# Block numbers of the next turn carried in registers across the edge loops of a four-layer graph network, and ring slots given free at the start of each loop's preamble

**Trace summary.** The page is one execution under the profiler, slowest core; times in us unless marked ns, Lnnn a source line. Parts: engine busy times, 40 slices in busy tenths (PEclk is TensorE's granted clock), DMA queues, the critical chain, the costliest instruction groups (busy, mean ns, idle before and its releaser), DMA issues. The chain is left out here.

```text
span 3965.7 us, 59714 instructions
## 1 busy us (share of the span) xinstructions
PE 2791.1 (70%) x13639; PEld 1620.5 (41%) x13639; DVE 2931.2 (74%) x6788; ACT 935.8 (24%) x2734; POOL 2591.3 (65%) x2675
## 2 busy tenths in 40 slices
PE   5446789999998899599999977799999730000007
PEld 4336432222222688455555544455555420000004
DVE  7897548888887333289999977599999766666664
ACT  0001112222221232244444422122222120000004
POOL 0487567777766477677777747577777437777772
PEclk8555789999999899799999989899999865555558
DMA  4477347777766433377777732588877414444440
GB/s 196 142 255 242 104 124 212 204 204 201 203 197 172 79 71 70 75 211 212 211 210 211 202 69 77 168 237 239 233 231 234 114 59 108 108 108 108 108 105 33
DMA packets 429951, 629.44 MB, mean 159 GB/s; under 512 B 254237, under 2 KB 290690, under 8 KB 428688
## 3 DMA queue, kind: packets, MB, share of 16 engines
q0 software_dynamic: 168064, 505.00, 45.0%
q1 hardware_dynamic: 253328, 94.89, 9.7%
q10 hardware_dynamic: 8448, 28.18, 2.2%
HBM read 549.08 MB, written 78.40 MB: 158 GB/s over the span
## 5 line engine op out<-in xcount | busy, mean ns | idle before, releaser
L1274 POOL DMA_INDIRECT edge_ring<-tab,edge_rec x480 | 470.6, 980 | 199.9 <-issue 129.4
L2298 POOL DMA_INDIRECT state<-tab,edge_rec x480 | 454.0, 946 | 157.6 <-issue 145.9
L1937 PE MATMUL edge_psS<-edge_terms,ident 128*128 128x256 f32 x1952 | 474.1, 386 | 54.6 <-DVE edge_psS L1981 54.6
L1937 PEld LDWEIGHTS edge_psS<-edge_terms,ident 128*128 128x128 f32 x1952 | 361.1, 192 | 237.5 <-DVE edge_psS L1981 191.6
L2470 PE MATMUL gate_psT<-ident,gate_hb 128*128 128x128 f32 x50 | 9.9, 286 | 613.1 <-ACT gate_hb L2431 613.1
L1830 POOL DMA_INDIRECT state<-tab,edge_rec x360 | 340.4, 946 | 127.7 <-issue 104.8
L1830 POOL DMA_INDIRECT state<-tab,edge_feat x360 | 340.5, 946 | 124.5 <-issue 106.6
L1336 PE MATMUL edge_psX<-state,ident 128*128 x720 | 381.2, 639 | 51.8 <-DVE edge_ring L1365 51.5
L1365 DVE TENSOR_TENSOR edge_ring<-edge_psX,edge_ring 128x1024 f32<-128x1024 f32 x240 | 293.9, 1224 | 95.7 <-PE edge_psX L1345 50.0
L1956 PE MATMUL edge_psX<-state,ident 128*128 128x512 f32 x720 | 345.7, 603 | 17.3 <-DMA state<-tab,edge_feat 15.0
L2009 DVE TENSOR_TENSOR edge_prod<-edge_psX,state 128x1024 f32<-128x1024 f32 x240 | 293.9, 1225 | 11.8 <-PE edge_psX L1956 8.8
(11 more groups left out here) (499 smaller groups left out, 6095.7 us busy)
## 6 DMA issues: line engine op xcount, KB each, us to landing
sorted_d<-state SPq DMA_DIRECT2D x8, 2312.0 KB
feat_d<-state SPq DMA_DIRECT2D x32, 528.0 KB, 6.0
edge_feat<-sorted_d SPq DMA_DIRECT2D x116, 136.0 KB
edge_feat<-feat_d SPq DMA_DIRECT2D x113, 132.0 KB
state<-tab,edge_rec POOLq DMA_INDIRECT x840
state<-src_rows ACTq DMA_DIRECT2D x26, 512.0 KB
state<-low_rows ACTq DMA_DIRECT2D x26, 512.0 KB
edge_ring<-tab,edge_rec POOLq DMA_INDIRECT x600
```

Of the source, the lines that this page charges most:

```text
L1274: pool.indirect_dma_start(out=ring[:, k, s, :], out_offset=None, in_=S["tab0"][:, :], in_offset=bass.IndirectOffsetOnAxis(ap=rec[:, k, R_S ...
L1937: last = pe.matmul(so_far, S["ident"][:, :], terms[:, s, :], start=False, stop=(s == QE - 1), skip_group_check=True)
L2298: pool.indirect_dma_start(out=ring[:, k, s, :], out_offset=None, in_=S["tab3"][:, :], in_offset=bass.IndirectOffsetOnAxis(ap=rec[:, k, R_S ...
```

**Starting point.**

| | before |
|---|---|
| time, median of 3 runs | 3966.34 us (3964.24 to 3967.25) |
| the profiled execution: time, span | 3967.49 us, 3965.7 us |
| VectorE busy | 2931.2 us (74% of the span) |
| TensorE busy | 2791.1 us (70%) |
| GpSimd busy | 2591.3 us (65%) |
| ScalarE busy | 935.8 us (24%) |
| layer 0 edge loop, VectorE's first to last addition | 565.4 to 1304.5 us |
| layer 1 edge loop, VectorE's first to last product | 1689.5 to 2295.5 us |
| layer 1, last gather issued | 2274.9 us |
| layer 2 edge loop, first to last product | 2528.0 to 3153.1 us |
| layer 2, last gather issued | 3142.0 us |

**Computes.**

```python
def _L0_gnn_ref(h, edge_index, edge_attr, eW1, ...):       # relu(x @ W1 + b1) summed by dst
    m_in = jnp.concatenate([h[src], h[dst], edge_attr], axis=1)
    m = _mlp(m_in, eW1, eb1, eW2, eb2)
    agg = jax.ops.segment_sum(m, dst, num_segments=h.shape[0])
...
def _L1_gnn_ref(...):                                      # 4 heads; layer 2 is alike with 8
    mod_k = K[src] + 0.2 * rel[:, None, :]
    scores = jnp.einsum('ehd,ehd->eh', Q[dst], mod_k) / D ** 0.5
    ex = jnp.exp(scores - seg_max[dst])
    w = ex / denom[dst]
    agg = jax.ops.segment_sum(w[:, :, None] * V[src], dst, num_segments=N)
...
def _L3_gnn_ref(...):                                      # one head, then a gated cell
    e = jax.nn.leaky_relu(a_src[src] + a_dst[dst], NEG_SLOPE)
    agg = jax.ops.segment_sum(alpha[:, None] * xp[src], dst, num_segments=N)
```

**Change tried.** A register now outlives the turn: the block number of the next turn's first step (`head`), and the number of this turn's last step, which the next turn needs first (`tail`), are read inside the last steps of a turn, and the turn starts with their values. This is done on VectorE and TensorE in layer 0, and on VectorE and ScalarE in layers 1 and 2. VectorE posts the slots free before its preamble (memsets, the wait for the edge weights) instead of behind it, in all four loops. The loads of the edge weights move from SyncE's queue to ScalarE's, and in layer 0 the row group's loads stand behind the first step's. In layer 0, too, a slot is given back behind the next step's first addition instead of at the end of its own step.

```diff
+class Carried:
+
+
+
+    def __init__(self, eng, name):
+        self.eng, self.reg = eng, eng.alloc_register(name)
+
+    def load(self, ap):
+        self.eng.reg_load(self.reg, ap)
+
+    def clear(self):
+        self.eng.reg_mov(self.reg, 0)
+
+    def value(self):
+        return self.eng.snap(self.reg, min_val=0, max_val=NB - 1)
+
...
             def _(sp):
-                for h in range(2):
-                    sp.dma_start(w_edge[h * ED:(h + 1) * ED, :], A["L0_gnn_eW1"][2 * D:2 * D + ED, :]).then_inc(s_w, 16)
...
-                sp.wait_ge(scattered.cleared, 1)
                 with nc.Fori(0, ROW_TURNS, engines=[sp.engine], hint_back_edge=True) as t:
-                    hold(sp, scattered.stored[0], t * (16 * HERE))
-                    scattered.load_group(sp, 0, t)
                     for q in range(AQ):
                         load_kept(t, q)
+                        if q == 0:
+                            sp.wait_ge(scattered.cleared, 1)
+                            hold(sp, scattered.stored[0], t * (16 * HERE))
+                            scattered.load_group(sp, 0, t)
                 with nc.Fori(ROW_TURNS, m, engines=[sp.engine], hint_back_edge=True) as t:
...
+                sp.dma_start(rec[:, 0, :], S["rec_d0"][:, 0, :]).then_inc(s_rec[0], 16)
...
+                for h in range(2):
+                    act.dma_start(w_edge[h * ED:(h + 1) * ED, :], A["L0_gnn_eW1"][2 * D:2 * D + ED, :]).then_inc(s_w, 16)
...
+                head = Carried(pe, "edge0_pe_head")
+                pe.wait_ge(s_rec[0], 16)
+                head.load(rec[0:1, 0, R_BLOCK:R_BLOCK + 1])
                 with nc.Fori(0, n, engines=[pe.engine], hint_back_edge=True) as t:
-                    b = block_of(pe, t, 0)
...
+                            elif h:
+                                hold(pe, s_rec[0], uses(t, AQ, RING_0) * 16)
+                                head.load(rec[0:1, 0, R_BLOCK:R_BLOCK + 1])
...
-                scattered.clear(dve)
-                dve.nop().then_inc(s_xr, 2)
                 for k in range(RING_0):
                     dve.nop().then_inc(s_done[k], 1)
+                dve.nop().then_inc(s_xr, 2)
+                scattered.clear(dve)
                 n = turns(dve)
+                head = Carried(dve, "edge0_dve_head")
+                dve.wait_ge(s_rec[0], 16)
+                head.load(rec[0:1, 0, R_BLOCK:R_BLOCK + 1])
                 with nc.Fori(0, n, engines=[dve.engine], hint_back_edge=True) as t:
                     step = Chain(dve, s_v, t * CH)
-                    b_next = block_of(dve, t, 0)
+                    b_next = head.value()
                     for q in range(AQ):
                         k, b = q % RING_0, b_next
                         for h in range(2):
...
                             both = ring[:, k, 2 * h:2 * h + 2, :]
                             dve.wait_ge(s_x, t * (2 * AQ) + (2 * q + h + 1))
                             dve.tensor_tensor(both, psX[:, 2 * h:2 * h + 2, :], both, ALU.add).then_inc(s_xr, 1)
+                            if h == 0 and q:
+                                dve.nop().then_inc(s_done[(q - 1) % RING_0], 1)
                             if h and q < AQ - 1:
                                 b_next = block_of(dve, t, q + 1)
+                            elif h:
+                                hold(dve, s_rec[0], uses(t, AQ, RING_0) * 16)
+                                head.load(rec[0:1, 0, R_BLOCK:R_BLOCK + 1])
...
-                        dve.nop().then_inc(s_done[k], 1)
+                    dve.nop().then_inc(s_done[k], 1)
...
-                for h in range(2):
-                    if layer == 2:
-                        sp.dma_start(w_edge[h * ED:(h + 1) * ED, :], A["L2_gnn_We"][:, :]).then_inc(s_w, 16)
-                    else:
-                        sp.dma_start(w_edge[h * ED:(h + 1) * ED, :].rearrange("p (i d) -> p i d", i=heads),
-                                     bc(A["L1_gnn_rel_w"][:, :], 1, [ED, heads, hd])).then_inc(s_w, 16)
...
+                tail = Carried(act, f"edge{layer}_act_tail")
...
+                for h in range(2):
+                    if layer == 2:
+                        act.dma_start(w_edge[h * ED:(h + 1) * ED, :], A["L2_gnn_We"][:, :]).then_inc(s_w, 16)
+                    else:
+                        act.dma_start(w_edge[h * ED:(h + 1) * ED, :].rearrange("p (i d) -> p i d", i=heads),
+                                      bc(A["L1_gnn_rel_w"][:, :], 1, [ED, heads, hd])).then_inc(s_w, 16)
...
+                tail.clear()
                 with nc.Fori(0, n, engines=[act.engine], hint_back_edge=True) as t:
-                    b = block_of(RING - 1)
+                    b = tail.value()
...
+                        else:
+                            hold(act, s_rec[RING - 1], uses(t, k, RING) * 16)
+                            tail.load(rec[0:1, RING - 1, BLOCK:BLOCK + 1])
...
+                dve.nop().then_inc(s_terms, 2 * (RING - 1))
                 pre = Chain(dve, s_v)
-                dve.wait_ge(s_w, 32)
                 pre(dve.memset(rec[:, RING - 1, :], 0))
                 pre(dve.memset(ring[RING - 1][:, :, D:D2], 0.0))
                 pre(dve.memset(w[:, 0:QE, :], 0.0))
                 pre(dve.memset(w[:, QE, :], 1.0))
                 pre(dve.memset(terms[:, :, :], 0.0))
+                dve.wait_ge(s_w, 32)
                 if layer == 1:
                     pre(dve.tensor_scalar(w_edge[:, :], w_edge[:, :], 0.2, None, ALU.mult))
                 dve.nop().then_inc(s_wr, 1)
                 dve.nop().then_inc(s_xr, 2)
-                dve.nop().then_inc(s_terms, 2 * (RING - 1))
                 dve.wait_ge(s_open, 1)
                 dve.wait_ge(s_sum, 1)
                 n = turns(dve)
+                tail, head = Carried(dve, f"edge{layer}_dve_tail"), Carried(dve, f"edge{layer}_dve_head")
+                tail.clear()
+                dve.wait_ge(s_rec[0], 16)
+                head.load(rec[0:1, 0, BLOCK:BLOCK + 1])
                 with nc.Fori(0, n, engines=[dve.engine], hint_back_edge=True) as t:
                     step = Chain(dve, s_v, t * CH + PRE)
-                    b_prev, b = block_of(RING - 1), block_of(0, t)
+                    b_prev, b = tail.value(), head.value()
                     for k in range(AQ):
...
-                        b_next = block_of(k + 1, t) if k < AQ - 1 else None
+                        if k < AQ - 2:
+                            b_next = block_of(k + 1, t)
+                        elif k == AQ - 2:
+                            hold(dve, s_rec[RING - 1], uses(t, AQ - 1, RING) * 16)
+                            tail.load(rec[0:1, RING - 1, BLOCK:BLOCK + 1])
+                            b_next = tail.value()
+                        else:
+                            hold(dve, s_rec[0], uses(t, AQ, RING) * 16)
+                            head.load(rec[0:1, 0, BLOCK:BLOCK + 1])
+                            b_next = None
...
+                for k in range(RING - 1):
+                    dve.nop().then_inc(s_done[k], 1)
                 pre = Chain(dve, s_v)
                 pre(dve.memset(rec[:, RING - 1, :], 0))
                 pre(dve.memset(ring[:, RING - 1, :, :], 0.0))
                 pre(dve.memset(wgt[:, 1, 0:QE], 0.0))
                 pre(dve.memset(wgt[:, 1, QE:ROWS], 1.0))
-                for k in range(RING - 1):
-                    dve.nop().then_inc(s_done[k], 1)
```

More of the change, by code:

```diff
@@ L1324, in _ @@
                 n = turns(pe)
+                head = Carried(pe, "edge0_pe_head")
+                pe.wait_ge(s_rec[0], 16)
+                head.load(rec[0:1, 0, R_BLOCK:R_BLOCK + 1])
                 with nc.Fori(0, n, engines=[pe.engine], hint_back_edge=True) as t:
-                    b = block_of(pe, t, 0)
+                    b = head.value()
                     for q in range(AQ):
```

**After the run.** Change in run time: -1.3%.

The changed kernel takes 3914.01 us (median of 4 runs, 3907.36 to 3920.51) beside 3966.8 us before (median of 4 runs, 3964.24 to 3968.54): 52.8 us less, a ratio of 0.9867 with a 95% interval of 0.9849 to 0.9886.

What follows compares the result with a forecast made beforehand. VectorE was taken to pace layers 0 to 2, GpSimd's gathers layer 3 and layer 2's end. Gains of 24, 21, 9 and 2 us sum to 56 us, cut to 50 for gathers: 3916 us, range 3894 to 3940 us.

Steps and rivals of the forecast that it cites:

- The read's price: Turn starts in the attention layers: moving the block-number reads away saves about 1.2 us a turn, 17 us a layer.
- Layer 1: Reads at turn starts 17 us, records leaving with the weights in the opening 4 us: 21 us gained.
- Layer 2: Of its 21 us only 9 us kept, since TensorE already waits 15.0 us for gathers near its end.
- Layer 0: 14 turn starts at 0.9 us each, 12 us; later slot release on at most 120 steps, about 8 us; 24 us in all.
- Openings: Preambles before the edge loops: 4 us gained for each of layers 0 to 2 and 2 us for layer 3.
- The danger named: Later slot release starves layer 0's ring of four: 0.6 us on 120 steps, 72 us lost, 3990 us; chance of slower 0.02.

**Why the prediction was right, and where its terms were off.**

The forecast was 3916 us, 50 us less; measured were 3914.01 us, 52.8 us less. The main cause of the measured gain is that VectorE, which sets the pace of the edge loops of layers 0 to 2, no longer stands still at each turn's start while it reads block numbers into registers. With the registers carried over the turns' ends and nothing else, the kernel took 31.4 us less; with only the slots given free ahead of the preambles and the weights moved to ScalarE's queue, 12.5 us less; with only layer 0's slot released behind the next addition, 7.9 us less. The three add up to 51.8 us, beside 50.0 us for the whole change on the same chip.

The mechanism was right; that the total came within 3 us is partly luck. The four layers were given 24, 21, 9 and 2 us, 56 us together, and the sum was cut to 50 us by judgement. Their loops and openings measured 22.5, 19.5, 9.7 and 0.9 us, 52.6 us together. The 9 us of layer 2 were chosen, not worked out from a row.

- **The read's price.** It was taken as 1.2 us a turn in the attention layers, since ScalarE began its own turn after 0.59 us with its read not yet used. The start fell from 1.79 to 0.48 us, so it was 1.31 us. With one of the two reads left in place the start came after 1.14 us: each read costs 0.65 us, one after the other. On VectorE's sequencer a read is a load of 302 ns, 190 ns of register operations and a check of 23 ns. "DMA: Bandwidth & Descriptors" of the Trainium skill (section "Latency and other measured facts") gives a floor of about 600 ns for a `tensor_load`. The 0.65 us that a whole read costs at a turn's start are near it; the load's own record, 302 ns, is half of it, and there the measurement decides. The 0.48 us that are left at a turn's start contain the loop's branch, whose record on VectorE is 61 ns in the median (55 to 90 ns). "Advanced Engine Details and Errata" of the Trainium skill (section "Control Flow Timing") gives about 108 ns for a compare-and-branch; the trace does not agree. With 210 ns of register operations on the same line, the branch's 61 ns are over half of the 0.48 us; what the rest is, no run here shows.
- **Only VectorE's reads count.** With the registers on VectorE alone the kernel took 34.1 us less than before (ratio 0.9911, interval 0.9894 to 0.9928), which cannot be told from the 31.4 us with all three engines (0.9921, 0.9904 to 0.9937). In layer 0 the trace of the kernel before puts the 1.60 us down to TensorE; the prediction gave 0.9 us of them to VectorE's read all the same. That holds but for the size: with TensorE's program unchanged the median start fell from 1.58 to 0.82 us, so the read cost 0.76 us.
- **Layer 1** was given 21 us (17 for the reads, 4 for the opening) and got 19.5: 14.8 in the loop (606.0 to 591.2 us) and 4.7 in the opening (35.5 to 30.8 us). The loop falls short of 14 x 1.31 = 18.3 us since GpSimd's gathers are nearly as long: the last of them starts 20.6 us ahead of VectorE's last product before, and 8.6 us ahead after. With a quarter of the gathers left out of both kernels the difference of the loops is 18.1 us.
- **Layer 2** was given 9 us and got 9.7: 5.6 in the loop (625.2 to 619.6 us) and 4.1 in the opening. That gathers take back most of the gain was right: with a quarter left out of both kernels the difference is 17.4 us, and with all of them VectorE's waits for TensorE's products and ScalarE's weights grew from 17.9 to 30.2 us within the loop. Why the gathers are late there the prediction did not say, and it is not their number. In the last turn GpSimd waits 14.4 us for records that SyncE loads one by one behind landed edge rows (14.0 us in the kernel before). With the records loaded two steps ahead the loop took 603.0 us, 16.1 us less than the changed kernel's 619.1 us on the same chip, with just as many gathers.
- **Layer 0** was given 24 us: 12 for the reads, 8 for the later release of a slot, 4 for the opening. It got 19.1 us in the loop (739.1 to 720.0 us) and 3.4 us in the opening. The reads were over-sized, 0.76 us a turn or 10.6 us in all. The release was sized well: alone it made the kernel 7.9 us faster, and the short gaps behind the write of a block's sum add up to 23.1 us before and 13.5 us after. Taken out of the changed kernel it cost the loop 14 us, 720.0 to 734.0 us, of which 10 us are these gaps; the rest is in single longer waits and stays open.
- **Openings** were taken as 4 us for each of layers 0 to 2 and measured 3.4, 4.7 and 4.1 us. Layer 3's was taken as 2 us and is 0.5 us. That term was too large: the preamble there is 1.5 us of memsets (3254.85 to 3256.39 us in the kernel before), so little more could be gained. The records did leave 1.3 us sooner behind its start (0.44 us instead of 1.78 us), but the preamble itself started 0.8 us later behind the last table row; why is open.
- **The danger named**, that slots given back later starve layer 0's ring of four at some 0.6 us a step (a price that no row stood behind), did not come: the late release alone made the kernel faster, and GpSimd's gathers stay 16 us ahead of VectorE at the loop's end (1264.4 against 1280.8 us).

**What to carry to other kernels.**

A register that is read at a loop's turn is idle time for the engine that sets the pace, 0.65 us a read here, while the same read in mid-turn vanishes behind queued work; carry it over the turn's end, and only on the engine that sets the pace. Before such a gain is booked, compare that engine's loop with the next slowest one's: here VectorE had 18.3 us to give in each attention layer and the loops got 14.8 and 5.6 us of it, because the gathers were hardly ahead. Where gathers hold the loop back, look at what the gathering engine waits for and not only at its number of gathers: records loaded two steps ahead in a single turn gave another 14.0 us, and the fastest kernel tried, which has this and one release less at a turn's end in layer 0, takes 3899.96 us (ratio to before 0.9823, interval 0.981 to 0.9837).

**What the runs showed of the hardware that was not expected.**

- Two reads of a register from on-chip memory on one engine do not overlap: 1.79, 1.14 and 0.48 us at a turn's start with two, one and none. On the sequencer each is a load of 302 ns, 190 ns of register operations and a 23 ns check. On TensorE's and ScalarE's sequencers the load of layer 0's reads is 300 and 277 ns.
- A semaphore release that stands by itself on VectorE, directly behind the write of a block's sum, costs more than its own 21 ns record: moved behind the next addition, it brings the gap from 0.22 to 0.13 us. Why it costs that much no run shows.
- A wait's named releaser can mislead: layer 0's 1.60 us at a turn's start stood as a wait for TensorE, and fell to 0.84 us with TensorE's program unchanged, when VectorE's own read was moved.
- The scatter of runs does not tell the kernels apart: in the first set the changed kernel spread more (3907.36 to 3920.51 us, beside 3964.24 to 3968.54 us), in a later one it spread less (3916.05 to 3920.11 us, beside 3962.77 to 3973.17 us).
- GpSimd issues one gather of 128 rows every 1.25 us where nothing holds it up: 0.95 us of work and 0.30 us of gap.
